# An attention and expert kernel: each batch's output chain moved beside the next batch's units, the expert tiles in one block

## The chip, the cores and the metric

One core of a Trainium2 chip runs the whole kernel. The metric is the device time of one execution in microseconds. Lower is better.

## The reference

The input is 16 batches of 512 tokens with 128 features. It is normalised over the features (xn). Then two branches are added to it: self-attention with 16 heads of 8 features, and a mixture of 8 experts of which each token takes its best two.

```python
xn = layernorm(x)                                    # (16, 512, 128)
qkv = (xn @ Wqkv.T + bqkv).reshape(b, n, 16, 24).transpose(0, 2, 1, 3)
q, k, v = split(qkv, 3, axis=-1)
attn = softmax(einsum('bhqd,bhkd->bhqk', q, k) / sqrt(8))
att = einsum('bhqk,bhkd->bhqd', attn, v)             # heads joined, then @ Wo.T + bo
gate = softmax(xn @ gate_w + gate_b); topk_vals, topk_idx = top_k(gate, 2)
h = gelu(xn w1[e] + b1[e]); h = gelu(h w2[e] + b2[e]); expert = h w3[e] + b3[e]
out = x + attention(xn) + sum(topk_vals * expert[topk_idx])
```

## The kernel before

**Run-up.** SyncE (SP) loads x, VectorE normalises it, TensorE projects all batches to q, k and v, and SP parks these in memory. Queries and keys are split into three bfloat16 parts each, whose products are stacked to 72 rows per head (`qstack`, `kstack`, two sets that alternate by batch), so that bfloat16 matmuls give scores of float32 precision. Three further rows of `qstack` hold the split maximum of each query's scores, negated. The gates are worked out beside this, and VectorE's `place_experts` turns the counts per expert into the slots of each token (`base`), the spare slots (`spare`) and the expert of each of 72 tiles of 256 slots (`etile`).

**A batch has 16 units.** A unit is one quad of four heads against one chunk of 128 keys. TensorE computes the scores of two heads into two of four banks (`psS`), ScalarE takes their exponential in one instruction of 128 x 1024, then the other two heads. One unit later TensorE multiplies the exponentials with the values and sums into `psV` (`pv_unit`). The second half of the heads writes the same bank, so ScalarE copies `psV` to `ot` after unit 8 and after the last unit.

**The maxima run one batch ahead.** Beside the units of batch b, TensorE computes the scores of batch b + 1 the other way round, 64 tiles of 128 queries by 512 keys, into three banks in turn (`psM` with two banks, and `psX`), and VectorE takes the maximum of each (L1078). They are spread over 15 units, four or five in each: one after each pair of heads, the rest after the values step. TensorE waits to refill a bank until VectorE has reduced what was in it (`s_mx`).

**Between two batches** stands a chain (`AUX`, `between`): VectorE splits the maxima (`split_max`), TensorE transposes them into `psX`, VectorE copies them to `mT` (L1098), SP writes them to memory and reads them into `qstack`. TensorE does the last values step, ScalarE copies it, TensorE transposes the output in four parts into four banks, VectorE divides each by its sum (L1104, L1108), TensorE transposes the result (L804), ScalarE copies it (L719), TensorE multiplies by Wo (L873), and VectorE adds the residual (L1115). The next batch's values wait for that last step.

**Experts.** In batches 5, 6 and 7, 24 expert tiles each follow the units; the parts of the chain stand between those tiles. A tile is a transpose of its rows, three layers of matmuls, ScalarE's gelu after the first two and VectorE's bias after the last. Before this, GpSimd (POOL) scatters the tokens to their slots with indirect DMAs, paced by units over batches 0 to 4; from batch 8 on it gathers the results (a batch's eight gathers start every seventh unit, `PACE`), weighs them and adds them to the attention's result (`combine`). For the last batch this comes after everything else.

**Order.** Each engine runs its list in program order; semaphores alone join them. SP issues nearly all plain DMAs, in order: per batch the parked q, k and v, the residual input `xres`, the stacked rows by quads when the set of two batches ago is free, the maxima's write and read, and the row writes of batch b + 3. GpSimd splits q and k (`split`), adds biases (`place_v`, `add_bias`) and issues the indirect DMAs.

## Time and profile before

| what | value |
|---|---|
| median of 3 runs | 1232.46 us (1226.59 to 1245.22) |
| the profiled execution | 1232.89 us, span 1231.1 us |
| TensorE busy, share of the span | 1129.2 us, 92% |
| VectorE busy | 819.5 us, 67% |
| ScalarE busy | 708.1 us, 58% |
| GpSimd busy | 533.4 us, 43% |
| mean granted clock of TensorE | 0.942 of 2.4 GHz |

An engine's busy time counts its instructions from start to end and joins those that overlap. The granted clock is 1.00 at 2.4 GHz and 0.50 at 1.2 GHz. A share of the span mixes stages with different limits: the run-up to about 122 us, batches 0 to 5, the expert blocks inside batches 5 to 7, batches 8 to 15 and a tail.

### The profile page before, as it was taken

How to read it: one execution, taken by the hardware profiler on the slowest of the kernel's cores; microseconds unless marked ns; L12 is line 12 of the kernel's file. 1: busy time of each engine (PE TensorE's matmuls, PEld its weight loads, DVE VectorE, ACT ScalarE, POOL GpSimd, SP SyncE). 2: the span in 40 equal slices, each digit the busy share in tenths (PEclk: the TensorE clock that was granted, in tenths of full speed). 3: DMA queues.
4: the chain of work that ended last, by engine and by line, in shares of the span. 5: the costliest groups of instructions: out<-in, count | busy, mean ns of one | idle time of the engine just before them, and what ended most of it. 6: DMA issues, size and time to landing. Idle time of an engine off the chain costs nothing.

```text
span 1231.1 us, 30289 instructions
## 1 busy us (share of the span) xinstructions
PE 1129.2 (92%) x12514; PEld 599.7 (49%) x12514; DVE 819.5 (67%) x1611; ACT 708.1 (58%) x932; POOL 533.4 (43%) x637
## 2 busy tenths in 40 slices
PE   4879889899898999999999999998989889898985
PEld 2433334333333469854888379853433334333422
DVE  7798879696787942277223932277969689686910
ACT  3524657575565754466445754475747567474764
POOL 3434768586766200030000200047857687844621
PEclk9997899898988999999999999999989899798987
DMA  4975364543536467755785568636355454633100
GB/s 158 306 254 165 110 194 117 169 154 115 177 101 199 140 197 233 229 164 149 224 227 159 173 196 233 206 104 184 93 170 165 110 160 127 175 83 80 45 21 9
DMA packets 134830, 193.11 MB, mean 157 GB/s; under 512 B 13718, under 2 KB 107766, under 8 KB 134646
## 3 DMA queue, kind: packets, MB, share of 16 engines
q1 hardware_dynamic: 125990, 173.35, 46.9%
q0 software_dynamic: 8704, 17.84, 4.9%
q8 instruction: 99, 1.62, 0.6%
q14 instruction: 37, 0.30, 0.1%
HBM read 118.69 MB, written 72.35 MB: 155 GB/s over the span
## 4 chain that ended last, share of the span: by engine, by line
PE 84%; DVE 9%; ACT 3%; DMA 2%; issue 1%; POOL 1%; SPq 0%; POOLq 0%; DVEq 0%; ACTq 0%
PE psS L810 18%; PE psV L839 17%; PE psM L810 13%; PE psS L907 10%; PE psX L810 6%; PE psS L920 5%; PE psS L896 5%; DVE mx L1078 4%; PE psV L873 2%; PE psS L888 1%; DVE att L1108 1%; ACT probs L789 1%; PE psS L942 1%; PE psS L938 1%; PE psV L804 1%
## 5 line engine op out<-in xcount | busy, mean ns | idle before, releaser
L789 ACT ACTIVATE probs<-psS 128x1024 f32<-128x1024 f32 x512 | 497.4, 1021 | 226.6 <-PE psS L810 223.7
L1078 DVE TENSOR_REDUCE mx<-psM 128x1 f32<-128x512 f32 x688 | 448.9, 682 | 53.9 <-PE psM L810 43.8
L810 PE MATMUL psS<-qstack,kstack 75*32 75x512 bf16 x4096 | 329.9, 403 | 2.0 <-ACT probs L789 1.7
L839 PE MATMUL psV<-probs,v_s 128*32 128x512 f32 x2048 | 275.6, 615 | 0.6 <-ACT probs L789 0.6
L810 PE MATMUL psM<-kstack,qstack 72*32 72x512 bf16 x2752 | 267.8, 403 | 9.0 <-DVE mx L1078 9.0
L1078 DVE TENSOR_REDUCE mx<-psX 128x1 f32<-128x512 f32 x336 | 228.9, 681 | 11.3 <-PE psX L810 6.9
L612 POOL DMA_INDIRECT w_e<-slot_outs,slots x128 | 122.1, 954 | 218.7 <-ACT probs L789 188.4
L810 PEld LDWEIGHTS psS<-qstack,kstack 75*32 75x32 bf16 x4096 | 111.1, 101 | 124.2 <-issue 28.1
L810 PEld LDWEIGHTS psM<-kstack,qstack 72*32 72x32 bf16 x2752 | 75.2, 99 | 195.2 <-DVE mx L1078 122.5
L582 POOL DMA_INDIRECT slot_rows<-xn,slots x128 | 123.2, 962 | 63.4 <-ACT probs L789 33.7
L907 PE MATMUL psS<-h,w_e 128*128 128x256 f32 x576 | 147.6, 380 | 1.7 <-ACT h L724 1.7
L810 PE MATMUL psX<-kstack,qstack 72*32 72x512 bf16 x1344 | 137.1, 398 | 1.7 <-DVE mx L1078 1.7
L601 POOL TENSOR_TENSOR v_s<-v_f,bv_s 128x512 f32<-128x512 f32 x16 | 20.6, 1285 | 268.1 <-DMA v_f<-v_rows 267.8
L729 ACT ACTIVATE h<-psS,w_e 128x256 f32<-128x256 f32 x144 | 68.2, 473 | 111.7 <-PE psS L907 111.7
L1127 DVE TENSOR_TENSOR ys<-psS,w_e 128x256 f32<-128x256 f32 x72 | 30.5, 424 | 133.4 <-PE psS L920 133.4
L907 PEld LDWEIGHTS psS<-h,w_e 128*128 128x128 f32 x576 | 98.4, 190 | 10.7 <-ACT h L724 2.9
L839 PEld LDWEIGHTS psV<-probs,v_s 128*32 128x32 f32 x2048 | 62.2, 114 | 51.4 <-issue 4.1
L810 PEld LDWEIGHTS psX<-kstack,qstack 72*32 72x32 bf16 x1344 | 36.8, 99 | 83.5 <-DVE mx L1078 43.1
L724 ACT ACTIVATE h<-psS,w_e 128x256 f32<-128x256 f32 x144 | 60.3, 470 | 27.9 <-PE psS L896 27.9
L920 PE MATMUL psS<-w_e,h 128*128 128x128 f32 x576 | 75.9, 275 | 0.0
L920 PEld LDWEIGHTS psS<-w_e,h 128*128 128x128 f32 x576 | 74.2, 192 | 2.8
L896 PE MATMUL psS<-xT,w_e 128*128 128x256 f32 x288 | 73.9, 379 | 0.0
(171 smaller groups left out, 850.0 us busy)
## 6 DMA issues: line engine op xcount, KB each, us to landing
w_e<-in_wall SPq DMA_DIRECT2D x72, 578.0 KB, 4.1
stack_rows<-parts SPq DMA_DIRECT2D x90, 384.0 KB
qstack<-stack_rows SPq DMA_DIRECT2D x64, 288.0 KB
kstack<-stack_rows SPq DMA_DIRECT2D x64, 288.0 KB
xs<-slot_rows SPq DMA_DIRECT2D x72, 128.0 KB, 3.9
slot_outs<-ys SPq DMA_DIRECT2D x72, 128.0 KB, 4.0
qk_f<-qk_rows SPq DMA_DIRECT2D x13, 512.0 KB
xn<-in_x SPq DMA_DIRECT2D x8, 512.0 KB, 6.0
```

Source lines behind the costliest of these rows:

```text
L582: pool.indirect_dma_start(out=xs_d, out_offset=bass.IndirectOffsetOnAxis(ap=slots[:, k, t:t + 1], axis=0), in_=xn[:, t, :], in_offset=None ...
L612: pool.indirect_dma_start(out=gathered[g % 2][:, CH * k + c, :], out_offset=None, in_=ys_d, in_offset=bass.IndirectOffsetOnAxis(ap=slots[: ...
L724: act.activation(h1[:, c, :], psS[:, 0, c * SLOT:(c + 1) * SLOT], ACT.Gelu, bias=w_e[t % WBUFS][:, BIAT + c:BIAT + c + 1]).then_inc(s_h1, 1)
L729: act.activation(h2[:, c, :], psS[:, MID_BANKS[c], 0:SLOT], ACT.Gelu, bias=w_e[t % WBUFS][:, BIAT + 2 + c:BIAT + 3 + c]).then_inc(s_h2, 1)
L789: act.activation(probs[:, u % CH, 2 * half:2 * half + 2, :], psS[:, 2 * half:2 * half + 2, :], ACT.Exp, scale=SCALE).then_inc(s_exp, 1)
L810: mm = pe.matmul(dst[32 * n:32 * (n + 1), :], lhsT[:, 32 * n:32 * (n + 1)], rhs, start=True, stop=True, tile_position=(0, 32 * n))
L839: mm = pe.matmul(psV[32 * j:32 * (j + 1), :], v_s[par][:, kc, at:at + 32], probs[:, u % CH, j, :], start=(kc == 0 and not second), stop=(k ...
L896: mm = pe.matmul(psS[:, 0, c * SLOT:(c + 1) * SLOT], w[:, c * P:(c + 1) * P], xT[t % 2][:, :], start=True, stop=True)
L907: mm = pe.matmul(psS[:, MID_BANKS[c], 0:SLOT], w[:, at:at + P], h1[:, k, :], start=(k == 0), stop=(k == 1))
L920: mm = pe.matmul(psS[:, 2, c * P:(c + 1) * P], h2[:, k, c * P:(c + 1) * P], w[:, at:at + D], start=(k == 0), stop=(k == 1))
L1078: dve.reduce_max(mx[:, c, col:col + 1], max_banks[(CH * h + c) % 3], AX.X).then_inc(s_mx, 1)
L1127: dve.tensor_tensor(ys[t % XBUFS][:, :, :], psS[:, 2, 0:2 * D].rearrange("p (c d) -> p c d", d=D), w[:, None, :].to_broadcast([P, 2, D]), ...
```

## The change

The chain of batch b no longer stands between the batches. Its steps run inside the units of batch b + 1: the last values step and its copy in unit 0, output transposes and divisions in pairs in units 1 and 2, the attention transposes in unit 3, Wo and the residual in unit 4 (`CHAIN`). All of these use one bank, `psX`, instead of several (`turned_out`, `out_bank`). The maxima run a quarter of a batch further ahead: units 0 to 11 of batch b hold tiles 16 to 63 of batch b + 1, units 12 to 15 tiles 0 to 15 of batch b + 2 (`max_stream`); the split, the transposes and the copy of the finished maxima stand in unit 12 (`max_turn`). Batch 0 holds all 64 tiles of batch 1 in its first twelve units. While `psX` serves the chain, that is for tiles 0 to 35, the maxima use two banks in turn, else three (`max_bank`). The last batch keeps its chain at the end (`LAST_CHAIN`).

All 72 expert tiles follow batch 5 in one block. Gathers start every ninth unit, from batch 6 on. SP writes and reads the maxima ahead of the third quad's rows, and loads `xres` after the first quad's. `place_experts` loses its last two parts: VectorE finds the spare slots in unit 6 of batch 1 and the experts of the tiles in unit 6 of batch 2. GpSimd weighs the last batch's gathered rows beside its units and adds them to `xres` (`fold`), so that VectorE's last sum is the output.

```diff
-MOE0, MOE1, PER = 5, 8, 24
+MOE0, MOE1, PER = 5, 6, 72
...
-        MAX_UNITS = 15
+        MAX_END = 12
...
-        AUX = ["max_turn", "pv_last", "out0", "out1", "out2", "out3", "att_turn", "wo"]
...
+        CHAIN = {1: ("out0", "out1"), 2: ("out2", "out3"), 3: ("att_turn",), 4: ("wo",)}
+        LAST_CHAIN = ("pv_last", "out0", "out1", "out2", "out3", "att_turn", "wo")
+
+        def chain(b, u):
+
+            return CHAIN.get(u, ()) if b else ()
+
+        def moe_steps():
+            steps = [("pv_last", None), ("slot_turn", 0), ("slot_turn", 1), ("up", 0)]
...
+        LEAD = QUAD * CH
+
+        def max_stream(b, u):
+
+            if u < MAX_END:
+                g, lo, n, at, last = b + 1, LEAD if b else 0, 4 * HEADS, u, MAX_END
+            else:
+                g, lo, n, at, last = b + 2, 0, LEAD, u - MAX_END, UNITS - MAX_END
+            first, end = (lo + (n - lo) * k // last for k in (at, at + 1))
+            return (g, first, end) if g < NB else (g, 0, 0)
+
+        FREE_X = LEAD + 5 * (4 * HEADS - LEAD) // MAX_END
+
+        def max_bank(g, i):
+
+            return i % 3 if g < 2 or i >= FREE_X else i % 2
...
+        def turned_out(b, c):
+
+            if has_next(b):
+                return psX[:, 2 * P * (c % 2):2 * P * (c % 2 + 1)]
             return (psV[:, :], psM[:, 1, :], psM[:, 0, :], psX[:, :])[c]
...
-        PACE = 7
+        PACE = 9
```

SyncE, per batch:

```diff
-                        if q == HEADS // QUAD - 1 and has_next(b):
-                            write_max(b + 1, 1 - par)
-                            read_max(b + 1, 1 - par)
-
+                    if b + 2 < NB:
                         sp.wait_ge(s_st, 2 * UNITS * b + 2 * CH * (q + 1))
+                    if q == 2 and has_next(b):
+                        write_max(b + 1, 1 - par)
+                        read_max(b + 1, 1 - par)
+                    if b + 2 < NB:
                         read_rows(par, q)
...
+                    if q == 0:
+                        sp.wait_ge(s_res, AHEAD + b)
+                        sp.dma_start(xres[:, :, :].rearrange("p c d -> p (c d)"),
+                                     x_v[bass.ds(b, 1)].rearrange("b p k -> (b p) k")).then_inc(s_xres, 16)
```

GpSimd, for the last batch:

```diff
+                if has_next(b):
+                    ins.then_inc(s_xb, 1)
+                else:
+                    ins.then_inc(s_half, 1)
+                    fold(b)
+
+            def fold(g):
+
+                pool.wait_ge(s_gath[g % 2], 16 * 2 * CH * (g // 2 + 1))
+                for k in range(2):
+                    rows = gathered[g % 2][:, CH * k:CH * (k + 1), :]
+                    for c in range(CH):
+                        t = CH * g + c
+                        pool.tensor_scalar(rows[:, c, :], rows[:, c, :], (gate1, gate2)[k][:, t:t + 1], 0.0,
+                                           ALU.mult, ALU.add).then_inc(s_weigh, 1)
+                    pool.wait_ge(s_weigh, CH * (2 * g + k + 1))
+                    pool.wait_ge(s_half, g + 1 + k)
+                    pool.tensor_tensor(xres[:, :, :], xres[:, :, :], rows, ALU.add) \
+                        .then_inc((s_half, s_xb)[k], 1)
```

TensorE, tiles of maxima, and the first values step of a batch:

```diff
+        def same_bank_free(g, i):
+
+            n = 4 * HEADS * g + i - 1
+            while n >= 0 and max_bank(n // (4 * HEADS), n % (4 * HEADS)) != max_bank(g, i):
+                n -= 1
+            return n + 1
...
-                    if i >= 3:
-                        pe.wait_ge(s_mx, 4 * HEADS * g + i - 2)
-                    quarters(max_banks[i % 3], qstack[par][0:STACK, h, c * P:(c + 1) * P],
+                    if same_bank_free(g, i):
+                        pe.wait_ge(s_mx, same_bank_free(g, i))
+                    if g >= 2 and max_bank(g, i) == 2 and i < FREE_X + 3:
+
+                        pe.wait_ge(s_res, AHEAD + g - 1)
+                    quarters(max_banks[max_bank(g, i)], qstack[par][0:STACK, h, c * P:(c + 1) * P],
...
                 if u == 0:
-                    pe.wait_ge(s_res, AHEAD + b)
+                    if b:
+                        pe.wait_ge(s_ot, 2 * b)
```

TensorE, output transposes, and the batch:

```diff
+                    if has_next(b):
+                        if c == 0:
+                            pe.wait_ge(s_mT, b + 2)
+                        elif c == 2:
+                            pe.wait_ge(s_norm, CH * b + 2)
...
+                        max_tiles(g, cuts[half], cuts[half + 1])
                     if u:
                         pv_unit(b, par, u - 1)
-                    if has_next(b):
-                        max_tiles(b + 1, i + (par + 1) // 2, 1 - par, cuts[2], cuts[3])
-                for kind, t in between(b, moe):
+                    elif b and not is_moe(b - 1):
+                        pv_unit(b - 1, 1 - par, UNITS - 1)
+                    max_tiles(g, cuts[2], cuts[3])
+                    for kind in chain(b, u):
+                        step(kind, None, b - 1, 1 - par)
+                    if u == MAX_END and has_next(b):
+                        step("max_turn", None, b, par)
+                for kind, t in moe_steps() if moe else ():
                     step(kind, t, b, par, moe)
```

ScalarE and VectorE, the batch:

```diff
+                    if u == 0 and b and not is_moe(b - 1):
+                        step("pv_last", None, b - 1)
+                    for kind in chain(b, u):
+                        step(kind, None, b - 1)
...
                 for u in range(UNITS):
-                    if has_next(b):
-                        max_unit(b + 1, u)
-
-                if has_next(b):
-                    split_max(b + 1)
-                for kind, t in between(b, moe):
+                    if u == MAX_END and has_next(b):
+                        split_max(b + 1)
+                    max_tiles(*max_stream(b, u))
+                    for kind in chain(b, u):
+                        step(kind, None, b - 1, 1 - par)
+                    if u == MAX_END and has_next(b):
+                        step("max_turn", None, b, par)
+                    if (b, u) == (1, 6):
+                        find_spares()
+                    if (b, u) == (2, 6):
+                        find_experts()
```

## Rows read from the trace of the kernel before

**Rows 1.** Windows, one batch each: length, busy us (instructions) by engine, clock, DMA share, GB/s.

```profile
core 0: us, PE busy (x) PEld busy (x) DVE busy (x) ACT busy (x) POOL busy (x), PEclk, DMA share, GB/s
...
223.16:277.66 54.50, 50.43 (x664) 20.44 (x664) 43.85 (x78) 32.95 (x36) 37.56 (x40) 0.91 0.48 144
...
1010.83:1060.83 50.00, 45.77 (x664) 19.05 (x664) 43.33 (x78) 32.65 (x36) 38.43 (x50) 1.00 0.56 160
...
1172.10:1215.04 42.94, 37.76 (x404) 12.44 (x404) 2.60 (x9) 31.96 (x35) 6.57 (x11) 0.88 0.06 16
```

**Rows 2.** Timeline over the boundary of batches 3 and 4: start us, us, engine, line, instruction.

```profile
329.22 1.02 ACT L789 ACTIVATE probs<-psS 128x1024 f32<-128x1024 f32 x1
...
333.29 0.26 DVE L1104 RECIPROCAL rden<-psV 128x16 f32<-128x16 f32 x1 [1.73 <-PE psV L865]
...
335.05 0.29 DVE L1108 TENSOR_TENSOR att<-psX,rden 128x128 f32<-128x128 f32 x1
...
339.33 1.02 ACT L789 ACTIVATE probs<-psS 128x1024 f32<-128x1024 f32 x1 [2.65 <-PE psS L810]
```

**Rows 3.** Windows of a boundary and of batch 15.

```profile
172.00:176.00 4.00, 1.79 (x16) 1.27 (x12) 1.91 (x8) 0.60 (x1) 3.09 (x4) 1.00 0.42 112
176.00:180.00 4.00, 3.31 (x25) 2.24 (x28) 0.69 (x1) 0.89 (x2) 1.58 (x2) 0.61 0.93 247
...
1199.00:1207.00 8.00, 7.55 (x100) 2.17 (x96) 0.00 (x0) 7.82 (x10) 0.00 (x0) 1.00 0.01 2
```

**Rows 4.** The chain that ended last, pieces in order of time.

```profile
227.73 1.77 PE psV L873 x8
...
1006.38 1.89 DVE mx L1078 x3
...
1009.80 0.43 DVE mT L1098
1010.25 2.50 DMA max_rows<-mT
1012.76 4.12 DMA qstack<-max_rows
...
1024.09 0.22 PE psX L810 x4
...
1025.61 0.86 PE psV L839 x8
```

**Rows 5.** Timeline: one maxima bank filled, reduced and opened again (PEld loads weights).

```profile
534.56 0.39 PE L810 MATMUL psM<-kstack,qstack 72*32 72x512 bf16 x4
...
535.00 1.34 DVE L1078 TENSOR_REDUCE mx<-psM 128x1 f32<-128x512 f32 x2 [0.35 <-PE psM L810]
...
535.74 0.10 PEld L810 LDWEIGHTS psM<-kstack,qstack 72*32 72x32 bf16 x4 [0.43 <-DVE mx L1078]
```

**Rows 6.** Timeline of the tail.

```profile
1215.04 0.60 ACT L716 ACTIVATE ot<-psV 128x512 f32<-128x512 f32 x1 [1.19 <-PE psV L839]
...
1222.18 0.69 DVE L1115 TENSOR_TENSOR xn<-psV,xres 128x512 f32<-128x512 f32 x1 [3.96 <-PE psV L873]
...
1227.30 1.26 POOL L635 TENSOR_TENSOR w_e<-w_e 128x512 f32<-128x512 f32 x1
```

**Rows 7.** Timeline at the start of batch 0.

```profile
122.13 1.94 ACT L789 ACTIVATE probs<-psS 128x1024 f32<-128x1024 f32 x2
...
126.32 0.18 DVE L1204 TENSOR_SCALAR etile<-stats 128x36 uint32<-128x36 f32 x1
...
127.15 0.11 PEld L810 LDWEIGHTS psM<-kstack,qstack 72*32 72x32 bf16 x4 [4.48 <-DVE mx L1078]
```

**Rows 8.** Timeline of ScalarE over the first expert block.

```profile
440.94 0.60 ACT L716 ACTIVATE ot<-psV 128x512 f32<-128x512 f32 x1 [1.65 <-PE psV L839]
...
454.83 0.84 ACT L724 ACTIVATE h<-psS,w_e 128x256 f32<-128x256 f32 x2 [0.39 <-PE psS L896]
...
514.12 0.84 ACT L724 ACTIVATE h<-psS,w_e 128x256 f32<-128x256 f32 x2 [0.39 <-PE psS L896]
...
534.78 3.79 ACT L789 ACTIVATE probs<-psS 128x1024 f32<-128x1024 f32 x4 [0.57 <-PE psS L810]
```

More of the change, by code:

```diff
@@ L222, in so_far @@
             return sum(k == of for k, _ in RUN_UP[:RUN_UP.index((kind, g))])
-        AUX = ["max_turn", "pv_last", "out0", "out1", "out2", "out3", "att_turn", "wo"]
-        def between(b, moe):
-            aux = [(a, None) for a in AUX if has_next(b) or a != "max_turn"]
-            if not moe:
-                return aux
-            steps = aux[0:2] + [("slot_turn", 0), ("slot_turn", 1), ("up", 0)]
-            aux = aux[2:]
+        CHAIN = {1: ("out0", "out1"), 2: ("out2", "out3"), 3: ("att_turn",), 4: ("wo",)}
[4 more added lines that the diff above has]
+            steps = [("pv_last", None), ("slot_turn", 0), ("slot_turn", 1), ("up", 0)]
             for t in range(PER):
@@ L702, in _ @@
             batches(body)
-            combine(NB - 1)
         @block.scalar
@@ L786, in body @@
                         act.wait_ge(s_st, 2 * UNITS * b + 2 * u + half + 1)
-                        if u >= CH and half == 0:
+                        if UNITS * b + u >= CH and half == 0:
                             act.wait_ge(s_pvu, UNITS * b + u - CH + 1)
@@ L999, in body @@
                 pe.wait_ge(s_mrow, 16 * (b + 1))
-                tiles = [min(4 * HEADS, 4 * HEADS * u // MAX_UNITS) for u in range(UNITS + 1)]
                 for u in range(UNITS):
                     q, kc = u // CH, u % CH
-                    cuts = [min(tiles[u] + n, tiles[u + 1]) for n in range(3)] + [tiles[u + 1]]
+                    g, first, last = max_stream(b, u)
+                    cuts = [min(first + n, last) for n in range(3)] + [last]
                     for half in range(2):
-                        if u == 0 and half == 1:
-                            if moe:
-                                pe.wait_ge(s_y, AHEAD + PER * (b - MOE0))
-                            elif b >= MOE1:
-                                pe.wait_ge(s_y, AHEAD + ETILES)
-                        if u:
+                        if u == 0 and half == 1 and MOE0 < b <= MOE1:
+                            pe.wait_ge(s_y, AHEAD + PER * (b - MOE0))
+                        if b or u:
                             pe.wait_ge(s_exp, 2 * UNITS * b + 2 * u + half - 1)
@@ L1072, in normalise, with max_tiles @@
                 ins.then_inc(s_xn, 1)
-            def max_unit(g, h):
-                for c in range(CH):
-                    dve.wait_ge(s_mxmm, 4 * HEADS * g + CH * h + c + 1)
-                    col = head(h // QUAD, h % QUAD)
-                    dve.reduce_max(mx[:, c, col:col + 1], max_banks[(CH * h + c) % 3], AX.X).then_inc(s_mx, 1)
+            def max_tiles(g, first, last):
+                for i in range(first, last):
+                    dve.wait_ge(s_mxmm, 4 * HEADS * g + i + 1)
+                    col = head(i // (QUAD * CH), i // CH % QUAD)
+                    dve.reduce_max(mx[:, i % CH, col:col + 1], max_banks[max_bank(g, i)], AX.X).then_inc(s_mx, 1)
             def split_max(g):
@@ L1114, in step @@
                         scattered(b)
[L1115 removed]
+                    total = xn[:, CH * b:CH * (b + 1), :]
+                    if not has_next(b):
+                        dve.wait_ge(s_out[b % 2], 16 * (b // 2))
+                        total = outbuf[b % 2]
+                    dve.tensor_tensor(total, out_bank(b).rearrange("p (c d) -> p c d", d=D),
                                       xres[:, :, :], ALU.add).then_inc(s_res, 1)
@@ L1189, in place_experts, with find_spares @@
                 link(dve.tensor_tensor(first_spare, base, first_spare, ALU.subtract))
+            def find_spares():
+                count = sums[:, 1, 0:NE]
                 marks, j = v3(spare_marks), spare_j[:, 0:SPARE]
@@ L1240, in body @@
                 for u in range(UNITS):
-                    if has_next(b):
-                        max_unit(b + 1, u)
-                if has_next(b):
-                    split_max(b + 1)
-                for kind, t in between(b, moe):
+                    if u == MAX_END and has_next(b):
[9 more added lines that the diff above has]
+                        find_experts()
+                for kind, t in moe_steps() if moe else ():
                     step(kind, t, b, par, moe)
             batches(body)
+            for kind in LAST_CHAIN:
+                step(kind, None, NB - 1, (NB - 1) % 2)
 def kernel(**inputs):
```

88 lines of the change are left out of this document (44 added, 44 removed).

## The prediction

> **What bounds the kernel now.** I read the windows from one copy of the second half of the attention output to the next, one batch each. A plain batch takes 54.50 us, and in 43.85 of them VectorE is busy; one batch whose clock never fell took 50.00, and the last, which has no maxima to find for a successor, 42.94 [rows 1]. The reader is to see that TensorE is nearly always called busy, and that the granted clock is 0.91 in the long batches. Next the timeline over one boundary: the last exponential of batch 3 starts at 329.22, the first of batch 4 at 339.33, and between them four engines hand one small tile round, four divisions alone from 333.29 to 335.34 [rows 2]. Then short windows: TensorE is busy 1.79 of 4.00 us in that chain at granted clock 1.00, and in the next window it is granted 0.61, that is partly the 1.2 GHz level [rows 3]. So each plain boundary costs the chain and, mostly, a second toll: 54.50 against 50.00, some 4.2 to 4.5 us, for matmuls at half clock.
>
> Inside a batch the chain of waits is all TensorE: 0.22 us for one tile of maxima (four matmuls), so 0.43 for two heads of scores, 0.86 for one step of probabilities times values [rows 4]. A unit has two score pairs, four tiles of maxima and one values step: 2 x 0.43 + 4 x 0.215 + 0.86 = 2.58 us. VectorE reduces three tiles in 1.89, so with 0.68 for the last one starts every 0.60 [rows 4]: four need 2.4. Both engines are nearly full, and that is the point of this case: the chain is not removed, it moves beside work that has little room.
>
> **What the chain adds to TensorE.** Four matmul steps of wo took 1.77 us in the chain, at half clock, so 0.89 at full [rows 4]. The window that holds the other transposes, eight of output and four of attention, has 1.79 us of TensorE [rows 3]. Each busy piece counts a tail, the 0.17 by which the busy 0.39 of a tile exceeds the 0.22 that it takes in the chain [rows 4, 5]; less some three tails it is 1.3, or 0.43 for four transposes. The maxima's transposes add 0.22. Sum 2.4, so 16 x 2.58 + 2.4 = 43.7 us a batch is the floor by TensorE; by VectorE it is 64 x 0.60 = 38.4, plus splitting the maxima (the 1.53 us from the last reduction's end to the copy [rows 4], less 0.4 for the transposes: 1.1), that copy 0.43, four divisions 2.05 [rows 2], the residual 0.69 [rows 6]: 42.7.
>
> **What two banks cost.** While psX serves the chain (units 12 to 15 and 0 to 4) the maxima alternate between two banks. No row of before has that, so I work it from the loop of one bank: fill at 534.56, reduction at 535.00 (0.44), 0.68 long, next weights for that bank at 535.74 (0.06 after) [rows 5]: 1.2 us from fill to refill, when VectorE is free. In a unit the order is scores, tile a, scores, tile b, values, tiles c and d. With two banks, a needs c of the unit before. That c was filled 0.43 before the unit began, so its bank opens at about 0.78, and a could have gone at 0.43: 0.35 lost. The other three find their banks open. A plain two-bank unit is 2.93.
>
> The units with chain steps, followed the same way (times from the unit's start, VectorE in order):
> - unit 0: 2.93; unit 1: 2.93 + 0.43 for two output transposes = 3.36;
> - unit 2: two divisions (1.0 us) sit on VectorE ahead of a's reduction, so c waits 0.44 and d 0.39; 2.58 + 0.43 + 0.83 = 3.84;
> - unit 3: the same again, smaller, 3.49; unit 4: the gap that the attention transposes leave lets VectorE catch up, 2.58 + 0.89 = 3.47;
> - units 5 to 11: three banks, 2.58 each, 18.06;
> - unit 12: the split stands ahead of the tiles, a waits for the very last tile before it (0.94) and d for b (0.38), and the turn costs 0.22: 4.11; then 2.74, 2.76, 2.92.
> Sum 47.7, taken as **48.0** a batch. Bounds: 44.5 if VectorE's slack and TensorE's queue hide every stall (floor 43.7 and a little for joints), and 51.4 if nothing of VectorE's 4.3 us of small steps is hidden (44 + 9 x 0.35 + 4.3). I take the sum, as the loop is measured and the order is written down.
>
> **Waits that move.** ScalarE copies the last output in unit 0 and attention in unit 3; it has 2.58 us for two exponentials of 1.94 together [rows 7], so 0.60 more fits, and TensorE's next values step comes later than the copy. SyncE now writes and reads the maxima before the third quarter's rows; behind it wait that row read and the six row writes of batch b + 3, first needed a batch later. The maxima's copy ends about 5.3 us into unit 12 and the next batch's scores start at 12.5: 7.2 us of cover. A write of 2.50 and a read of 4.12 were the slow pair in before [rows 4], 6.6, so nothing is late, with little to spare. The load of xres waits for the residual of unit 4 to 5; SyncE has nothing due until unit 7. GpSimd was busy 37.56 in a batch of scatters [rows 1], plus issue gaps; at 48 us it is nearly full, but what it feeds is due twelve units later. Gathers at every ninth unit instead of seventh keep it no fuller than before.
>
> **Batch 0.** TensorE waited 4.48 us for VectorE, which ran the expert tables until 126.50 [rows 7]. With spares and experts taken out that stall goes. What is late next is VectorE itself: batch 0 now has 80 tiles, 64 of them in twelve units, 64 x 0.60 = 38.4, then units 12 to 15, 12.5; with a joint 52 from the first exponential at 122.13 [rows 7]. The moved tables I charge at 4 in all, in batches 1 and 2: bounds are nothing, if VectorE's 0.18 a unit of slack and the queue swallow them, and the 4.48 that they cost here, to which I stay near, as VectorE is no emptier there.
>
> **The expert block.** Tiles follow one another at (514.12 - 454.83) / 16 = 3.706 us; one block took 93.84 us from the copy at 440.94 to the next exponential at 534.78 [rows 8]. Less the chain inside it (2.2 of the 2.4, as the maxima's turn lies ahead of the copy), and with 48 tiles more at 3.706: 269.5, and 0.4 because the copy comes that much later than a plain next start: 269.9. Three blocks already ended without a gap, so one block gains nothing by itself.
>
> **The end.** Batch 14 finds no maxima in its last four units, four times about 1.95 instead of 12.5: 43.4. Batch 15 is ScalarE's: 31.96 of busy time [rows 1] at 7.82 of 8.00 [rows 3] is 32.7, with the last values step and one wait for attention 34.9. The tail was 1215.04 to 1231.1; the gated rows are now folded ahead, which takes out GpSimd's combine from the residual's end at 1222.87 to 1228.56, 5.7 us [rows 6]: 10.4 remain.
>
> **Sum.** 122.1 + 52 + 13 x 48.0 + 4 + 269.9 + 43.4 + 34.9 + 10.4 = 1160.7 of span; the profiled execution lay 1.8 above its span (1232.89 against 1231.1, and within 0.1% of the median 1232.46), so **1163 us**.
>
> **Rivals.** (1) The stalls are hidden: 44.5 a batch, 13 x 3.5 less, 1117. For it: tiles of a saturated VectorE queue back to back; against: the two-bank wait is TensorE's own order. (2) VectorE's steps are all exposed: 51.4 a batch, 13 x 3.4 more, 1207. (3) The clock falls in each batch, in units 1 to 4 or at 12: I price it as the 4.2 us that part the 50.00 batch from its neighbours, 13 times, 1217. Unit 12 is busy 2.8 of 4.1 us by my sum. Against it: in batch 15 TensorE pauses in every unit, busy 7.55 of 8.00, and is granted 1.00 [rows 3]; the chain that came before a fall was far emptier. The Trainium skill (TensorE: Matmul & The Clock Gate, section A second HAM failure mode: psum-queue depth-cycling) says that going round the PSUM banks can make TensorE idle briefly so often that its clock swings between the levels; by that, rival 3 would be the result, and the trace of batch 15 does not agree, though its pauses are ScalarE's. (4) Slower: the maxima's rows arrive late. If the write and read take over 7.2 us, the next batch's first scores wait, and TensorE with them; from about 8.7 us on, with 4.2 for the clock that such a hole brings down, the batch is 48 + 1.5 + 4.2 = 53.7, 13 times, and the time 1237, above before. For it: both transfers queue behind row reads, and in four batches a store that waits for GpSimd's combine stands ahead on SyncE; against: 6.6 was the worst on the chain. That the chain does not run beside the units at all I do not count: no step of it waits for a batch's end.
>
> **Chances.** Forecast 0.62, rival 1 0.13, rival 2 0.10, rival 3 0.09, rival 4 0.06. The range takes in rivals 1 and 2, whose ends are the bounds of the unknown stalls: 1117 to 1207. Within 2% of 1232.46 is 1208 to 1257, about what a measurement of this kernel can tell from no change. Faster 0.84, same 0.10, slower 0.06.
>
> **What would show it.** Right: exponentials of units 5 to 11 2.6 apart, of unit 2 about 3.8, of unit 12 about 4.1, batches 48 apart, granted clock 1.00 from batch 1 to 15; TensorE waiting for VectorE's reductions some 4 us a batch; one table pair around 72 tiles at 3.71; TensorE not waiting for the maxima's rows. Wrong: a granted clock of 0.9 in plain batches, a wait on the maxima's read at batch starts, an expert tile pitch above 3.8, or VectorE without idle time in units 5 to 11, which would mean that its steps and not TensorE's set the pace.

## The result, and the profile after

| | before | after |
|---|---|---|
| median | 1229.91 us (1226.59 to 1245.22) | 1179.03 us (1172.63 to 1187.03) |
| ratio to before | | 0.9598, 95% interval 0.9511 to 0.9685 |
| the profiled execution | 1232.89 us, span 1231.1 | 1187.03 us, span 1185.1 |
| first exponential | 122.13 | 130.96 |

Faster by 4.0%; the forecast was 1163, the range 1117 to 1207. The profiled execution of the changed kernel is the longest of its four. A second measurement of the same kernel (a0 below) gave 1181.17 us and a ratio of 0.9639 (0.9574 to 0.9703). Medians take in every execution; ratios leave out the slow ones, over 1.5% above the fastest.

Windows of the changed kernel, one batch each, as in [rows 1]: batch 2, a plain batch, batch 12, batch 14.

```profile
233.09:287.65 54.56, 49.37 (x672) 19.35 (x668) 47.93 (x84) 33.31 (x36) 41.61 (x44) 0.94 0.50 150
755.48:803.91 48.43, 46.72 (x672) 19.68 (x668) 43.92 (x78) 33.08 (x36) 30.93 (x38) 1.00 0.52 148
...
998.33:1048.29 49.96, 46.90 (x672) 19.28 (x668) 45.55 (x78) 33.08 (x36) 31.48 (x41) 1.00 0.50 145
1096.74:1141.39 44.65, 42.81 (x600) 17.25 (x592) 32.62 (x60) 32.52 (x36) 21.19 (x26) 1.00 0.17 45
```

A plain batch takes 48.43 us at granted clock 1.00, for 54.50 at 0.91; the forecast was 48.0. Two batches stand out: batch 2 with the expert tables, 54.56, and batch 12, 49.96, that has no other work than its neighbours. The clock on the page, tenths by slice:

```profile
PEclk9975999989999999999999999999999999999998
```

It is low in the third and fourth slice (the run-up) and once below 9 in batch 2 (the first 8), and 9 from there to the last slice.

Timeline of ScalarE over batch 7: the exponentials of units 0 to 6 and 12 to 15, and of unit 0 of batch 8.

```profile
753.31 2.09 ACT L837 ACTIVATE probs<-psS 128x1024 f32<-128x1024 f32 x2 [0.92 <-PE psS L866]
...
756.32 2.00 ACT L837 ACTIVATE probs<-psS 128x1024 f32<-128x1024 f32 x2 [0.25 <-PE psS L866]
759.95 1.94 ACT L837 ACTIVATE probs<-psS 128x1024 f32<-128x1024 f32 x2 [1.62 <-PE psS L866]
763.70 1.94 ACT L837 ACTIVATE probs<-psS 128x1024 f32<-128x1024 f32 x2 [1.81 <-PE psS L866]
...
767.07 1.94 ACT L837 ACTIVATE probs<-psS 128x1024 f32<-128x1024 f32 x2
770.87 1.94 ACT L837 ACTIVATE probs<-psS 128x1024 f32<-128x1024 f32 x2 [1.86 <-PE psS L866]
773.47 1.94 ACT L837 ACTIVATE probs<-psS 128x1024 f32<-128x1024 f32 x2 [0.66 <-PE psS L866]
...
789.09 1.02 ACT L837 ACTIVATE probs<-psS 128x1024 f32<-128x1024 f32 x1 [0.67 <-PE psS L866]
...
793.29 1.94 ACT L837 ACTIVATE probs<-psS 128x1024 f32<-128x1024 f32 x2 [1.51 <-PE psS L866]
795.89 2.01 ACT L837 ACTIVATE probs<-psS 128x1024 f32<-128x1024 f32 x2 [0.66 <-PE psS L866]
798.82 2.01 ACT L837 ACTIVATE probs<-psS 128x1024 f32<-128x1024 f32 x2 [0.92 <-PE psS L866]
801.75 2.09 ACT L837 ACTIVATE probs<-psS 128x1024 f32<-128x1024 f32 x2 [0.92 <-PE psS L866]
```

The differences of the starts are the units: 3.01, 3.63, 3.75, 3.37, 3.80, then 2.60 seven times, 4.20, and 2.60, 2.93, 2.93. No hole is left where [rows 2] had 10.1 us between two exponentials.

Timeline of VectorE, GpSimd and TensorE's weight loads over the tables of batch 2, in order of time:

```profile
254.17 1.16 POOL L542 TENSOR_TENSOR qk_r<-qk_f,parts 128x512 f32<-128x512 f32 x1
254.23 1.42 DVE L1274 TENSOR_TENSOR stats<-iota_s,xT 128x288 f32<-128x288 f32 x1
...
256.24 1.15 POOL L547 TENSOR_TENSOR parts<-qk_r,parts 128x512 bf16<-128x512 f32 x1
256.39 1.31 DVE L1274 TENSOR_TENSOR stats<-iota_s,xT 128x288 f32<-128x288 f32 x1
...
258.28 1.15 POOL L542 TENSOR_TENSOR qk_r<-qk_f,parts 128x512 f32<-128x512 f32 x1
258.32 0.68 DVE L1142 TENSOR_REDUCE mx<-psX 128x1 f32<-128x512 f32 x1
...
259.05 0.11 PEld L866 LDWEIGHTS psX<-kstack,qstack 72*32 72x32 bf16 x4 [4.19 <-DVE mx L1142]
```

Each table comparison ends 0.31 us after a two-input operation of GpSimd ends (255.65 after 255.33; 257.70 after 257.39), so it was held until GpSimd was done; with no such operation beside it, the same step takes 0.45 (e3 below, batch 3). The reduction at 258.32 reads PSUM and takes its 0.68 beside such a GpSimd operation. TensorE waits 4.19 us, and the windows (columns as in [rows 3]) show what follows:

```profile
254.09:257.09 3.00, 1.49 (x20) 0.35 (x12) 2.90 (x5) 1.53 (x2) 2.64 (x3) 1.00 0.46 123
257.09:260.09 3.00, 1.03 (x12) 0.45 (x16) 2.93 (x6) 0.00 (x0) 2.53 (x4) 0.54 0.37 82
260.09:263.09 3.00, 3.00 (x32) 1.00 (x24) 2.08 (x4) 2.05 (x2) 2.34 (x4) 0.50 0.00 0
```

TensorE is busy 2.5 of 6 us; in the next three it is busy throughout, at granted clock 0.50, that is at 1.2 GHz.

The rows that answer to [rows 7], [rows 8] and [rows 6]: batch 0's start, the expert block, the tail (timeline).

```profile
130.96 1.94 ACT L837 ACTIVATE probs<-psS 128x1024 f32<-128x1024 f32 x2
...
131.25 1.29 DVE L1142 TENSOR_REDUCE mx<-psM 128x1 f32<-128x512 f32 x2 [2.94 <-PE psM L866]
...
431.85 0.60 ACT L764 ACTIVATE ot<-psV 128x512 f32<-128x512 f32 x1 [1.37 <-PE psV L899]
...
441.50 0.20 PEld L952 LDWEIGHTS psS<-ident_s,xs 128*128 128x128 f32 x2 [2.47 <-DMA xs<-slot_rows]
...
449.09 0.84 ACT L772 ACTIVATE h<-psS,w_e 128x256 f32<-128x256 f32 x2 [0.39 <-PE psS L960]
...
697.33 0.84 ACT L772 ACTIVATE h<-psS,w_e 128x256 f32<-128x256 f32 x2 [0.39 <-PE psS L960]
...
705.49 1.94 ACT L837 ACTIVATE probs<-psS 128x1024 f32<-128x1024 f32 x2 [0.28 <-PE psS L866]
...
1175.20 0.60 ACT L764 ACTIVATE ot<-psV 128x512 f32<-128x512 f32 x1 [1.19 <-PE psV L899]
```

VectorE begins maxima 0.29 us after batch 0's first exponential. 67 expert tiles take 248.24 us, 3.705 each, as before; the fourth waited 2.47 us for its rows, and in the 3.4 us from 441.60 on the granted clock was 0.51. From the copy at 1175.20 to the span's end, 1185.1, the tail is 9.9 us.

### The profile page after: what moved, and what is told of

Read it like the earlier page. It is cut to its first block, busy times and chain, and to the rows that moved or that the text cites. A ratio compares the mean times of both kernels' runs of the same rounds, so it can differ in the third digit from the quotient of the medians.

```text
span 1185.1 us, 30419 instructions
## 1 busy us (share of the span) xinstructions
PE 1114.2 (94%) x12513; PEld 595.3 (50%) x12514; DVE 825.7 (70%) x1611; ACT 706.5 (60%) x928; POOL 534.0 (45%) x637
## 4 chain that ended last, share of the span: by engine, by line
PE 77%; DVE 16%; ACT 2%; DMA 2%; issue 2%; SPq 1%; POOL 0%; DVEq 0%
PE psV L899 15%; PE psM L866 14%; PE psS L866 14%; DVE mx L1142 13%; PE psS L971 10%; PE psS L984 5%; PE psS L960 5%; PE psX L866 3%; PE psS L1002 2%; PE psS L1006 2%; PE psX L937 1%; PE psS L952 1%; PE psV L1013 1%; ACT probs L837 1%; PE psX L929 1%
## 5 line engine op out<-in xcount | busy, mean ns | idle before, releaser
L1142 DVE TENSOR_REDUCE mx<-psM 128x1 f32<-128x512 f32 x856 | 552.6, 684 | 70.6 <-PE psM L866 60.0
L866 PE MATMUL psM<-kstack,qstack 72*32 72x512 bf16 x3424 | 320.4, 388 | 30.4 <-DVE mx L1142 24.2
L866 PE MATMUL psS<-qstack,kstack 75*32 75x512 bf16 x4096 | 312.6, 381 | 2.3 <-ACT probs L837 1.8
L641 POOL DMA_INDIRECT w_e<-slot_outs,slots x128 | 122.1, 954 | 372.2 <-ACT probs L837 342.3
L899 PE MATMUL psV<-probs,v_s 128*32 128x512 f32 x2048 | 266.6, 594 | 0.6 <-ACT probs L837 0.6
L866 PEld LDWEIGHTS psM<-kstack,qstack 72*32 72x32 bf16 x3424 | 92.6, 95 | 281.3 <-DVE mx L1142 196.5
L866 PEld LDWEIGHTS psS<-qstack,kstack 75*32 75x32 bf16 x4096 | 104.7, 96 | 99.8 <-ACT probs L837 14.7
L1142 DVE TENSOR_REDUCE mx<-psX 128x1 f32<-128x512 f32 x168 | 114.7, 683 | 10.5 <-PE psX L866 7.2
L866 PE MATMUL psX<-kstack,qstack 72*32 72x512 bf16 x672 | 70.1, 401 | 4.1 <-DVE mx L1142 4.1
L657 POOL TENSOR_SCALAR w_e<-w_e,gate 128x128 f32<-128x128 f32 x120 | 42.5, 372 | 63.3 <-ACT probs L837 58.0
L1189 DVE COPY xT<-psS 128x256 f32<-128x256 f32 x72 | 30.6, 425 | 51.1 <-PE psS L952 51.0
```

The lines of the kernel that those rows point to most:

```text
L641: pool.indirect_dma_start(out=gathered[g % 2][:, CH * k + c, :], out_offset=None, in_=ys_d, in_offset=bass.IndirectOffsetOnAxis(ap=slots[: ...
L657: pool.tensor_scalar(rows[:, c, :], rows[:, c, :], (gate1, gate2)[k][:, t:t + 1], 0.0, ALU.mult, ALU.add).then_inc(s_weigh, 1)
L866: mm = pe.matmul(dst[32 * n:32 * (n + 1), :], lhsT[:, 32 * n:32 * (n + 1)], rhs, start=True, stop=True, tile_position=(0, 32 * n))
L899: mm = pe.matmul(psV[32 * j:32 * (j + 1), :], v_s[par][:, kc, at:at + 32], probs[:, u % CH, j, :], start=(kc == 0 and not second), stop=(k ...
L1142: dve.reduce_max(mx[:, i % CH, col:col + 1], max_banks[max_bank(g, i)], AX.X).then_inc(s_mx, 1)
```

## The experiments

Times are medians; a ratio is to the kernel before. Three groups were each measured beside the same executions of the kernel before, and their members can be compared directly: a0, e3, e5, e6; then e1, e2, e4, e7; then e8, e9, e10.

**a0: the changed kernel again.** 

> The changed kernel as it is, a second time, on the chip that runs the three kernels beside it. My theory: plain batches again 48.4 apart at granted clock 1.00, batch 2 again about 54.5, and the first exponential anywhere from 122 to 131 us, because the 8.8 us by which the first trace of the changed kernel came later there are the run-up's clock of that execution and not the change; time 1170 to 1187. Rival: the later start belongs to the change (SyncE and GpSimd do their first transfers in another order), then the first exponential is again near 131 and the time near 1187.

1181.17 us, 0.9639 (0.9574 to 0.9703); first exponential 123.98, plain batches 48.45. The later start was that execution's run-up: with the same run-up, first exponentials lay between 122.01 and 130.51 in e3 to e10. The granted clock goes with it; why it was lower in some executions is not shown. One window each from 90 us on, the first trace of the changed kernel, then before:

```profile
90.00:131.00 41.00, 39.62 (x192) 17.11 (x196) 26.09 (x48) 13.30 (x22) 13.44 (x17) 0.58 0.39 127
```
```profile
90.00:122.00 32.00, 29.51 (x174) 13.48 (x166) 26.40 (x47) 11.83 (x20) 12.73 (x16) 0.76 0.50 163
```

Batches 1, 2, 3 and 12 took 50.77, 56.61, 50.16 and 49.93.

**e1: the kernel before, its chain filled with idle matmuls.**

```
+FILL = {"out0": 6, "att_turn": 6, "wo": 3}
+def fill(n, par):
+    for _ in range(n):
+        quarters(psS[:, 0, :], qstack[1 - par][0:STACK, 0, 0:P], kstack[1 - par][0:STACK, 0, :])
 def step(kind, t, b, par, moe=False):
+    if b >= 0 and has_next(b) and not MOE0 <= b < MOE1:
+        fill(FILL.get(kind, 0), par)
```

> The kernel before, with dummy matmuls (their results are never read) in the three waits of a plain batch's output chain: six groups of four ahead of the first output transpose, six ahead of the attention's transposes, three ahead of wo; about 0.21 us a group, so they fit into the waits. They change only how busy TensorE is between the batches. My theory: the boundary cost two things, the chain itself and a granted half clock after it, 4.2 to 4.5 us in a boundary that fell. With the dummies the clock stays at 1.00 there, about ten of the boundaries that fell give back 4.2 us each, and the kernel comes to about 1190 (ratio 0.96 to 0.97): so most of the change's gain would be clock, and the chain's own time was only a small part of it. Rival: the chain's waits are the cost, the clock follows from something else; then the batches stay at about 54 us and the time at 1225 or above.

1192.66 us, 0.9736 (0.9671 to 0.9801). Windows, first the batch of [rows 1], then its boundary:

```profile
224.37:274.67 50.30, 49.02 (x732) 20.37 (x728) 43.59 (x78) 32.64 (x36) 37.58 (x40) 1.00 0.51 157
...
227.00:231.00 4.00, 3.92 (x55) 2.16 (x50) 1.33 (x6) 0.60 (x1) 3.09 (x4) 1.00 0.80 208
```

The batch falls from 54.50 to 50.30 by work that nobody needs; the clock stays at 1.00. So the toll of 4.2 us a boundary is the clock's, brought on by TensorE's idleness in the chain, and by the ratios the dummies alone bring 2.6%, for the change's 4.0% (3.6% in a0): two thirds to three quarters of its gain is clock. What is left in a plain batch, 50.3 to 48.4, is the chain's own time less the new stalls.

**e2: the kernel before with one expert block.**

```
-MOE0, MOE1, PER = 5, 8, 24
+MOE0, MOE1, PER = 5, 6, 72
-        PACE = 7
+        PACE = 9
```

> The kernel before with one part of the change alone: the 72 expert tiles in one block after batch 5, in place of three of 24 after batches 5, 6 and 7 (and gathers at every ninth unit, as the later combines need it). My theory: one block gains nothing by itself and here loses: the ends of batches 6 and 7, which had the expert tiles beside their chain, become plain boundaries of 54.4 where a batch beside tiles cost about 48: 11 to 13 us more, 1240 to 1246, ratio 1.009. Rival: fewer entries and exits of the block (function tables, first loads of rows and weights) save some 3 to 5 us each and the time stays at 1232 or falls.

1244.4 us, 1.0169 (1.0102 to 1.0237): longer, by 12 to 29 us. The direction was mine; the ratio that I expected, 1.009, lies just under the interval. In its trace batches 5 to 7, which hold the tiles in both kernels, took 423.3 us, for 414.4 in the kernel before: 8.9 more, as two boundaries that had expert tiles beside them became plain ones. What makes up the rest is not shown, and the changed kernel with three blocks was not run, so what the block is worth beside the moved chain stays open.

**e3: the table steps one a unit.**

```
-if (b, u) == (2, 6):
-    find_experts()
+if b in (2, 3) and 6 <= u < 9:
+    find_experts(3 * (b - 2) + u - 6)      # one of the six steps
...
```

> The changed kernel, with the six steps of the expert tables issued one in each of units 6 to 8 of batches 2 and 3, where it issues all six in unit 6 of batch 2. My theory: batch 2 is 54.6 where its neighbours are 48.4 to 49.1 because six VectorE steps in a row leave the maxima's banks shut for 4.2 us, and a granted half clock follows; with one step a unit each fits into VectorE's slack, batches 2 and 3 come to 48.5 to 50, and the kernel is 4 to 6 us shorter (ratio to the changed kernel about 0.996). Rival: the steps cost their own time wherever they stand, as GpSimd slows them and VectorE has no slack: then the 6 us are only shared out between the two batches (51 to 52 each) and the time is the same.

1183.17 us against 1181.17: no gain. Batch 2 did fall to 49.66 and batch 3 was 48.79, so the steps cost little when spread; but in the same execution batches 1, 4 and 12 took 55.72, 51.77 and 51.69. The expected 4 to 6 us did not come out, and batches without tables were long: in these three a step that splits the maxima took 1.77 to 1.89 us, where 0.20 is usual (e8 and e9 below).

**e5: the first tile of unit 12 in a free bank.**

```
-FREE_X = LEAD + 5 * (4 * HEADS - LEAD) // MAX_END
+FREE_X = LEAD + 5 * (4 * HEADS - LEAD) // MAX_END + 1
-return i % 3 if g < 2 or i >= FREE_X else i % 2
+return i % 3 if g < 2 else (i + 1) % 3 if i >= FREE_X else i % 2
```

> The changed kernel, with the last 43 tiles of maxima moved on by one bank, so that the first tile of unit 12 doesn't need the bank of the very last tile before it (psX is taken one tile later). The prediction charged 0.94 us a batch for that wait. Plain reading: the wait goes, 13 x 0.94 = 12 us less, unit 12 is 3.3 us. My theory: the wait was only the first place where VectorE's backlog shows (the split of the maxima stands ahead of the tiles on VectorE), so the same time is lost at the second or third tile of unit 12; unit 12 stays at 4.0 to 4.2 us and the time within 3 us of the changed kernel.

1190.0 us against 1181.17. A plain batch takes 48.40, unit 12 still 4.20. TensorE waits before the first tile 0.23 us instead of the 0.84 of the changed kernel, and then before the third and fourth:

```profile
790.01 0.40 PE L866 MATMUL psM<-kstack,qstack 72*32 72x512 bf16 x4 [0.23 <-DVE mx L1142]
...
792.09 0.40 PE L866 MATMUL psM<-kstack,qstack 72*32 72x512 bf16 x4 [0.17 <-DVE mx L1142]
792.69 0.40 PE L866 MATMUL psM<-kstack,qstack 72*32 72x512 bf16 x4 [0.20 <-DVE mx L1142]
```

The bank's wait was VectorE's backlog in another place. By the ratios (0.9671 against 0.9639) the kernel is 4 us longer, which the intervals don't separate from nothing. Of the 8.9 us between the two profiled executions 5.6 are the run-up; two batches of 54.7 (3 and 12) add 9.3, and the others give back some 6. In those two the work is the same, but one VectorE step of 1.8 and 1.9 us, 0.2 elsewhere, is followed by 1.2 GHz. Windows in batch 12:

```profile
1034.77:1037.77 3.00, 1.29 (x16) 0.58 (x20) 2.93 (x7) 0.00 (x0) 0.27 (x1) 0.93 0.00 0
1037.77:1040.77 3.00, 3.00 (x28) 1.06 (x32) 1.53 (x4) 1.72 (x2) 0.00 (x0) 0.50 0.06 16
```

**e4: two banks everywhere.**

```
-return i % 3 if g < 2 or i >= FREE_X else i % 2
+return i % 3 if g < 2 else i % 2
```

> The changed kernel with two banks for the maxima in every unit, where it has three in units 5 to 11. This is the price of a bank by itself. My theory: seven units go from 2.60 to about 2.93, 0.33 each, 2.3 us a batch, 13 plain batches and the one beside the experts: 30 to 33 us more than the changed kernel, ratio to it 1.027, time about 1210. Rival: VectorE sets the pace and a third bank is not worth anything; units 5 to 11 stay at 2.60 and the time is the same. Rival from the clock: going round two banks all the time lets the granted clock fall; then batches of 54 or more and a time above 1235.

1203.76 us, 0.9833 (0.9764 to 0.9903): by the two ratios of the changed kernel 24 to 29 us more than it, a little under the 30 to 33 expected. A window of one batch, and two exponentials of units 6 and 7 in the timeline:

```profile
755.88:806.37 50.49, 48.02 (x672) 18.40 (x668) 44.43 (x78) 33.65 (x36) 30.85 (x38) 1.00 0.50 141
```
```profile
773.89 2.01 ACT L837 ACTIVATE probs<-psS 128x1024 f32<-128x1024 f32 x2 [0.66 <-PE psS L866]
776.81 2.01 ACT L837 ACTIVATE probs<-psS 128x1024 f32<-128x1024 f32 x2 [0.92 <-PE psS L866]
```

Units 6 to 11 come to 2.93, as worked out (unit 8, with ScalarE's copy, to 3.01). Unit 5 stays at 2.60, so six units grow and not seven, and a batch is 2.06 longer. TensorE pauses for a bank in nearly every unit here, and the granted clock is 1.00. The rule of the Trainium skill (TensorE: Matmul & The Clock Gate, section A second HAM failure mode: psum-queue depth-cycling) that the prediction weighed does not agree with this row.

**e6: the third bank lent to the maxima.**

```
+LENT = (8, 21)
-return i % 3 if g < 2 or i >= FREE_X else i % 2
+return i % 3 if g < 2 or i >= FREE_X or LENT[0] <= i < LENT[1] else i % 2
-if g >= 2 and max_bank(g, i) == 2 and i < FREE_X + 3:
+if g >= 2 and max_bank(g, i) == 2 and i < LENT[1]:
+    pe.wait_ge(s_mT, g)
+elif g >= 2 and max_bank(g, i) == 2 and i < FREE_X + 3:
...
+# ahead of out0
+if b + 2 < NB:
+    pe.wait_ge(s_mx, 4 * HEADS * (b + 2) + LENT[1])
```

> The changed kernel, with the third bank lent to the maxima in units 14, 15, 0 and the start of 1, between the copy of the turned maxima and the first output transposes (13 of the tiles that went between two banks go round three). My theory: a two-bank unit loses some 0.35 us against 2.60 and four of the ten two-bank units are relieved, so units 14, 15 and 0 come to 2.6 us (from 2.93, 2.93 and 3.01), 1.1 to 1.3 us a batch, 13 batches: 14 to 17 us less than the changed kernel (ratio about 0.987). Rival 1: VectorE, and not the bank, sets the pace there; nothing changes. Rival 2: the output chain now waits for the lent bank's last maxima and moves back by part of a unit, so units 1 to 4 lose what 14 to 0 gain; nothing changes.

1163.83 us against 1181.17, 0.9495 (0.9422 to 0.9568). A plain batch:

```profile
738.31:785.64 47.33, 46.20 (x672) 20.37 (x667) 43.62 (x79) 32.67 (x37) 30.38 (x36) 1.00 0.51 151
```

1.1 us less a batch, and the 17 us that were expected at most. Neither rival held: units 14, 15 and 0 are 2.60, so VectorE keeps up with that, and units 1 to 4 did not grow.

**e7: both edits.** 

> The changed kernel with both edits: the third bank lent to the maxima in units 14, 15, 0 and the start of 1, and the six table steps issued one a unit over batches 2 and 3. My theory: the gains add up, 14 to 17 us of the bank and 4 to 6 of the tables, about 20 us less than the changed kernel, ratio to it 0.983, about 1160, plain batches 47.2 and no batch above 49. Rival: neither gives anything, as VectorE's work is the bound and not its order; the time is that of the changed kernel.

1161.67 us, 0.9478 (0.943 to 0.9527), beside 0.9495 of the lent bank alone: the bank's gain is there (plain batches 47.3), that of the tables doesn't show in the time. Batches 2, 3 and 8 took 51.57, 51.01 and 50.83: in each a step that splits the maxima took 1.81 to 1.98 us and 3.4 us at granted clock 0.50 followed. The tables themselves lengthened units 7 to 9 by 0.8 us in batch 2 and 0.4 in batch 3.

**What made single batches long.** In the trace of a0 three steps that split the maxima were long. One of them (timeline, batch 12):

```profile
1028.63 1.70 DVE L1148 TENSOR_SCALAR mparts<-mx 128x64 bf16<-128x64 f32 x1
...
1028.97 1.29 POOL L668 TENSOR_TENSOR xres<-xres,bo_s 128x512 f32<-128x512 f32 x1
```

The step takes 0.20 in its neighbours. Here it ends at 1030.33, 0.07 after GpSimd's bias addition; the same holds, within 0.1, for the long steps of the other traces. The addition is issued behind unit 8's work, but GpSimd runs late by a part of a batch that differs, and so sometimes meets the split in unit 12.

**e8: the addition behind the split.**

```
-if u == UNITS // 2:
-    add_bias(b)
+if u == MAX_END:
+    if has_next(b):
+        pool.wait_ge(s_mT, b + 2)
+    add_bias(b)
```

> The changed kernel with GpSimd's addition of the output bias to xres (one tensor_tensor of 128x512, 1.29 us) moved behind the copy of the turned maxima of that batch, where it now falls anywhere from unit 7 to unit 12. My theory: in three batches of the second look at the changed kernel one of VectorE's short steps that split the maxima took 1.7 to 1.9 us instead of 0.2, each ending 0.06 us after that addition ended: a VectorE step between two SBUF tiles doesn't go on while GpSimd's two-input operation holds SBUF. These batches took 49.9 to 50.8 (54.7 where the half clock followed) instead of 48.45. With the addition later no splitting step is longer than 0.4 us, every plain batch but batch 2 (the tables) takes 48.4 to 48.8, and the kernel is 4 to 8 us shorter than the changed kernel (ratio to it 0.993 to 0.997). Rival: the long steps come from elsewhere (the queue of transfers, instruction fetch): then as many batches of 50 and more as before, and the same time.

1174.37 us, 0.9577 (0.9515 to 0.9638). No splitting step met the addition; batches 1, 3, 4 and 7 to 13 took between 48.42 and 49.07, batch 2 still 54.52. Of the batches' splitting steps two casts took 0.44, a little over the expected 0.4, and ended with an indirect DMA of GpSimd (timeline, batch 3):

```profile
321.40 0.96 POOL L611 DMA_INDIRECT slot_rows<-xn,slots  x1 [0.30 <-issue]
...
321.92 0.44 DVE L1155 CAST mparts<-mr 128x64 bf16<-128x64 f32 x1
```

By ratios it is 3 to 8 us less than the changed kernel, which the intervals do not separate from nothing. The traces do show the long steps gone: in each of the seven with the addition behind unit 8's work (the changed kernel twice, e3 to e7) the longest splitting step took 0.94 to 1.98 us.

**e9: the addition into the split.**

```
 if u == UNITS // 2:
+    if has_next(b):
+        pool.wait_ge(s_mp, 4 * (b + 1) + 1)
     add_bias(b)
```

> The changed kernel with the same addition on GpSimd released by the first splitting step of the maxima, so that it meets the other three in every batch. The same work, put where my theory says that it hurts. My theory: in each of the batches 1 to 4 and 6 to 13 (and 0 and 14 in part) one splitting step takes 1.4 to 1.9 us, unit 12 grows by 1.2 to 1.5 us, and where the half clock follows by 6; so 12 to 14 batches at 49.8 to 54.7: 15 to 80 us more than the changed kernel, likeliest 35. Rival: VectorE doesn't care what GpSimd does; the time is the same as the changed kernel's.

1187.51 us, 0.9697 (0.9635 to 0.976). In 12 batches the cast of the split is long (timeline in batch 11, then that batch's window):

```profile
984.00 1.28 POOL L668 TENSOR_TENSOR xres<-xres,bo_s 128x512 f32<-128x512 f32 x1 [4.57 <-issue]
984.16 1.17 DVE L1155 CAST mparts<-mr 128x64 bf16<-128x64 f32 x1
```
```profile
949.38:998.80 49.42, 46.95 (x672) 19.68 (x668) 44.98 (x78) 33.08 (x36) 33.25 (x42) 1.00 0.51 147
```

The mechanism is as the theory has it: the cast's end, 985.33, is 0.05 after the addition's, as in each of them (0.05 to 0.06). Its price was overrated: 49.4 a batch, 0.95 more, at granted clock 1.00, so 13 us more than e8, and by the ratios 7 to 12 more than the changed kernel, under the 15 to 80 expected.

The Trainium skill (SBUF — State Buffer, section SBUF: two separate sides) says why: one of VectorE's pairs of SBUF ports is shared with GpSimd, and of a GpSimd operation and a VectorE step that needs this pair (one in a two-port mode, or with two SBUF inputs) the first to start holds it for its whole instruction while the other stands still. The rows of e9 agree, as the cast began 0.16 us after the addition and ended behind it; that a cast, with its one input, ran in a two-port mode no row shows, and the row of a0 above does not agree with the order: the step is recorded there as the first to start, and was held all the same.

**e10: bank, addition and tables together.** The edits of e6 and e8, and the six table steps in units 9 to 11 of batches 2 and 3.

> The version that the runs so far point to: the changed kernel with the third bank lent to the maxima in units 14, 15, 0 and the start of 1 (17 us less by itself), the bias addition behind the copy of the turned maxima, and the six table steps one a unit in units 9 to 11 of batches 2 and 3, behind GpSimd's splitting of the next rows, with whose two-input steps they fell together. My theory: every plain batch from 1 to 13 takes 47.3 to 48, none more; against the kernel with the lent bank alone (batch 2 there 52.3, batch 12 50.4) 5 to 9 us less, so 1155 to 1159. Rival: the table steps cost their time anywhere (some 2 to 3 us more in batches 2 and 3) and the time is that of the lent bank alone, 1162 to 1165.

1155.35 us, 0.9426 (0.9372 to 0.9481), the fastest here. A plain batch, and batch 2:

```profile
734.86:782.19 47.33, 46.20 (x672) 20.09 (x667) 43.61 (x79) 32.66 (x36) 28.65 (x35) 1.00 0.52 150
...
222.30:272.29 49.99, 48.01 (x672) 20.41 (x665) 45.23 (x82) 32.65 (x36) 39.65 (x42) 0.97 0.54 165
```

Batches 7 to 13 are within 0.2 us of each other (the batch of 50.4 named above was batch 8 of e6). Batch 2 missed the expectation (48 at most): one table step still met a two-input operation of GpSimd (1.11 us at 251.14), which lengthened units 10 and 11 by 1.0. The rest is unit 12, 5.86 for 4.20, where the granted clock was 0.50 for 3.4 us.

## Why the prediction was right, and where it was not

The direction and the mechanism were right, the forecast 16 us low. Against its sum, in the profiled execution (spans 1160.7 and 1185.1; a batch counted from first exponential to first exponential):

| term | predicted | measured | difference |
|---|---|---|---|
| run-up | 122.1 | 130.96 | +8.8 |
| batch 0 | 52 | 50.9 | -1.1 |
| batches 1 to 4, tables | 196 | 201.1 | +5.1 |
| batch 5 and the expert block | 317.9 | 322.5 | +4.6 |
| batches 6 to 13 | 384 | 389.1 | +5.1 |
| batch 14, batch 15 | 78.3 | 80.6 | +2.3 |
| tail | 10.4 | 9.9 | -0.5 |

- **The bound.** That a boundary cost the chain and a clock toll of 4.2 to 4.5 is shown by e1: 4.2.
- **Two banks and units.** The two-bank unit was right to 0.01 (e4). Units 1 and 4 were mis-sized: 3.63 for 3.36 and 3.80 for 3.47; unit 0 took 3.01 for 2.93, unit 12 4.20 for 4.11; units 2 and 3 came out 0.1 shorter than worked out. Together 48.44 for 48.0, which over 12 plain batches is 5 us. The units had been worked out to 47.7; the rounding up to 48.0, with no row behind it, hid 0.3 of the miss by luck. Why unit 4 lost the 0.33 that VectorE's catching up should have saved, no run told apart.
- **The moved tables.** Charged at 4, bounded by 4.48; in batch 2 they cost 6.1 in this trace and 8.2 in a0, and the spares 0.7 in batch 1. The failed step is that bound: the 4.48 of [rows 7] is TensorE's wait alone, and the half clock that came with it in that very trace was left out. A window of the kernel before, columns as in [rows 1]:

```profile
126.00:130.00 4.00, 2.85 (x28) 1.15 (x32) 3.54 (x7) 1.07 (x2) 3.17 (x6) 0.50 0.53 183
```

Here the comparisons were held up by GpSimd to 1.42 and 1.31 (0.44 and 0.64 in the kernel before), TensorE waited 4.19, and a half clock followed again. One step a unit, batches 2 and 3 together were 1.6 over two plain ones (e3).

- **GpSimd.** The prediction asked who waits for GpSimd's results, and found nobody. It did not ask whom its operations hold up. That is the missing step behind batch 12 (1.5 us) and three batches of a0: e8 takes the long steps away, e9 puts them into 12 batches. The trace of the kernel before already had such a meeting: the step that finds the spare slots took 0.90 us at 123.16 and ended 0.03 behind a two-input operation of GpSimd; in the changed kernel, with none beside it, it takes 0.17.
- **The expert block.** The tile was right (3.705 for 3.706), and that one block gains nothing by itself (e2). The fourth tile's wait for its rows was not in the sum: 2.0 in a0, where batch 5 and the block were 2.5 over, and 2.47 here, where a half clock followed and they were 4.6 over.
- **Waits that move.** Right: TensorE waited for the maxima's rows 1.5 us in the whole execution (the chain's write is issued at 793.75, its read at 795.37, the next batch's scores follow from 801). The rival of late rows is out.
- **The end.** The last four units of batch 14, without maxima, took 9.3 for 7.8; no run told why.
- **The run-up** is not the change: the same code started exponentials at 122.0 to 131.0.
- **The rivals.** Hidden stalls: out, e4 and e6 show each bank's price. A clock that falls in every batch: out, 1.00 in plain batches (0.94 in batch 2, with the tables); but it was not empty, as unit 12 is the place where it fell in single batches (e5: TensorE busy 1.29 of 3.00 us, then granted 0.50). In a0 a like hole in batch 12 brought no fall, 49.93 at granted clock 1.00; why the clock fell behind the one and not the other isn't settled. VectorE's steps all exposed: out; they show in units 1 to 4 and 12 alone.

## What to carry to other kernels

When work is moved beside other work, cost it by the engine that its neighbours share with it, not only by who waits for its result: a GpSimd operation that nobody waits for can stop VectorE in the one unit where TensorE already waits for it. Price a stall with the half clock behind it, and not by its wait alone. Before an emptiness is filled with rearranged work, fill it with idle matmuls once: that tells how much of its price is the clock, here two thirds or more. Where a bank is held for a chain of small steps, look when it is idle in between; lending it out was worth a third as much as the whole change.

## What the runs showed that I had not expected

A step that splits the maxima, between SBUF tiles, ended 0.05 to 0.1 us after GpSimd's two-input operation when it was held by it (0.20 became up to 1.9, or 1.17), while reductions that read PSUM kept their 0.68 beside the same operation. A one-input operation of GpSimd can hold VectorE too: in e7 a table step of 0.18 took 0.59 and ended 0.04 behind a tensor_scalar.

In a0 such a step is recorded as beginning 0.34 us before GpSimd's operation and was still held. The indirect DMA issued just before is a part of this. Over all traces, 55 one-input steps of the split (tensor_scalar, cast) that began 0.52 to 0.74 us into an indirect DMA, with nothing else of GpSimd's beside them, ended with it (0.20 became up to 0.44, as in e8), while two-input steps kept their 0.23 there. But in e5 and e7 two-input steps that began 0.46 to 0.58 us ahead of an addition were held until it ended; whether GpSimd's recorded start is late stays open.

The run-up of one kernel differs by 9 us between executions, with its granted clock (0.58 against 0.76 from 90 us on).
